# Attention weights: the exponential moved behind the transpose, the mask added in PSUM, the denominators taken by TensorE

**Profile.** How to read it: one execution, slowest core, us unless ns; L and a number is a source line. 1 busy time by engine, 2 the same in 40 slices (tenths; PEclk the granted TensorE clock), 3 DMA queues, 4 the chain that set the end, 5 groups by cost and what they waited for, 6 DMA issues and landing times. The chain is left out here.

```text
span 6441.3 us, 78281 instructions
## 1 busy us (share of the span) xinstructions
PE 4846.4 (75%) x20996; PEld 2368.4 (37%) x20996; DVE 4591.2 (71%) x17033; ACT 3136.1 (49%) x5068; POOL 593.1 (9%) x519
## 2 busy tenths in 40 slices
PE   6488887876488648866586787688638877885999
PEld 5344443343134223432243344234313433442444
DVE  2222228997899779978897899799969997997000
ACT  1011115774377437744475577467626764774000
POOL 0000001110011101101010111011001101110000
PEclk8788885565566556655565556556655665565999
DMA  2211010000000000000000000000000000001211
GB/s 92 116 40 40 40 43 2 2 3 19 1 2 3 19 1 2 3 19 2 1 3 20 2 3 3 19 2 3 17 4 2 3 16 5 2 2 60 83 66 59
DMA packets 67571, 132.75 MB, mean 21 GB/s; under 512 B 22829, under 2 KB 44993, under 8 KB 61410
## 3 DMA queue, kind: packets, MB, share of 16 engines
q1 hardware_dynamic: 36198, 80.74, 3.5%
q10 hardware_dynamic: 30876, 46.65, 2.0%
HBM read 82.53 MB, written 44.83 MB: 20 GB/s over the span
## 5 line engine op out<-in xcount | busy, mean ns | idle before, releaser
L932 ACT ACTIVATE junk<-gap,thr 128x512 bf16<-128x512 f32 (+14 forms) x1440 | 1802.8, 1252 | 832.4 <-DVE thr L1030 818.5
L823 PE MATMUL at_ps_s<-at_kt,at_qt 32*128 32x512 f32 (+3 forms) x2560 | 1974.9, 929 | 140.9 <-DVE gap L997 97.7
L823 PEld LDWEIGHTS at_ps_s<-at_kt,at_qt 32*128 32x128 f32 x2560 | 727.4, 308 | 991.7 <-issue 754.4
L806 POOL TENSOR_SCALAR gap<-gap,row_max 128x1792 f32<-128x1792 f32 (+15 forms) x512 | 592.3, 1173 | 4342.3 <-DVE row_max L1003 2678.4
L841 PE MATMUL at_ps_t<-at_id_sb,prob 128*128 128x128 f32 x4352 | 988.5, 382 | 0.0
L853 PE MATMUL at_ps_o<-pt,v_sb 128*32 128x128 f32 x8704 | 598.7, 360 | 518.0 <-ACT pt L920 511.2
L1043 DVE MAX8 cand<-near 128x8 f32<-128x128 f32 (+20 forms) x5280 | 937.0, 252 | 4.4
L920 ACT ACTIVATE pt<-at_ps_t 128x512 f32<-128x512 f32 x1088 | 629.0, 592 | 610.3 <-PE at_ps_t L841 609.1
L997 DVE TENSOR_SCALAR_CACHE_REDUCE gap<-at_ps_s 128x1024 f32<-128x1024 f32 (+7 forms) x768 | 693.2, 903 | 259.0 <-PE at_ps_s L827 198.4
L841 PEld LDWEIGHTS at_ps_t<-at_id_sb,prob 128*128 128x128 f32 x4352 | 712.3, 196 | 192.0 <-issue 177.4
L1134 DVE SCALAR_TENSOR_TENSOR prob<-gap,cut,prob 128x512 f32<-128x512 f32 (+14 forms) x480 | 652.3, 1414 | 109.0 <-DVE flag L1097 87.3
(11 more groups left out here) (164 smaller groups left out, 3616.4 us busy)
## 6 DMA issues: line engine op xcount, KB each, us to landing
qk_d<-qk SPq DMA_DIRECT2D x16, 1024.0 KB, 3.9
xin<-x SPq DMA_DIRECT2D x16, 512.0 KB, 3.9
xt_d<-xt ACTq DMA_DIRECT2D x16, 512.0 KB, 2.7
h_xt<-xt_d ACTq DMA_DIRECT2D x4, 2048.0 KB, 14.0
w_sb<-wqk SPq DMA_DIRECT2D x8, 1024.0 KB, 6.8
at_kt<-qk_d SPq DMA_DIRECT2D x8, 1024.0 KB, 5.3
at_qt<-qk_d SPq DMA_DIRECT2D x8, 1024.0 KB, 7.4
at_d<-ot ACTq DMA_DIRECT2D x128, 64.0 KB, 1.6
```

Source lines behind the costliest of these rows:

```text
L806: nc.gpsimd.tensor_scalar(gap[:, s % 3, r, 0:n], gap[:, s % 3, r, 0:n], -1.0, row_max[:, s % 2, r:r + 1], ALU.mult, ALU.add).then_inc(gap_ ...
L823: mm = pe.matmul(ps_s[:, ch % 2, k:k + w], qt[rows, q0:q0 + P], kt[rows, k0 + k:k0 + k + w], start=True, stop=not diagonal, skip_group_che ...
L932: nc.scalar.activation(junk[:, 0:N], gap[:, s % 3, r, 0:N], ACT.Sign, bias=thr[:, s % 3, r:r + 1], scale=-1.0, accum_out=sums[:, s % 2, n, ...
```

**Starting point.**

| what | before |
|---|---|
| median of three runs | 6442.14 us |
| the profiled execution's span | 6441.3 us |
| TensorE matmul busy (PE) | 4846.4 us, 75% |
| TensorE weight load busy (PEld) | 2368.4 us, 37% |
| VectorE busy (DVE) | 4591.2 us, 71% |
| ScalarE busy (ACT) | 3136.1 us, 49% |
| GpSimd busy (POOL) | 593.1 us, 9% |

**Computes.**

```python
qr, kr = apply_rope(q, cos, sin), apply_rope(k, cos, sin)      # q: 32 heads, k and v: 8, repeated 4 times
draft = einsum('bhqd,bhkd->bhqk', qr, kr) + causal
num_remain = max(min(Sq, 128), Sq - int(Sq * 0.9))             # 205
_, draft_indices = top_k(draft, num_remain)
mask = full((B, H, Sq, Sq), neg); mask at draft_indices = 0; mask = where(causal_future, neg, mask)
scores = einsum('bhqd,bhkd->bhqk', qr, kr) / sqrt(32) + mask
attn = softmax(scores, axis=-1)
out = einsum('bhqk,bhkd->bhqd', attn, v)                       # then @ Wo.T
```

**Change tried.** The exponential pass over `gap`, the buffer `prob`, and the VectorE pass `keep` are gone. GpSimd makes a bf16 mask (BIG where the gap is above the cut, else 0). TensorE turns the gaps themselves and adds the turned mask by a product with the bf16 identity in the same PSUM region. ScalarE's read of the turned block is now exp(-x) and no copy. Four more products per block, with a weight tile of ones, sum the denominators into the columns beside the output, and VectorE takes their reciprocal there; the small transpose and the small product that spread the inverse over the partitions are gone. `gap` has four sizes of buffer in turn instead of three equal ones, and the mask has two.

```diff
                 for r in range(R):
-                        mm = pe.transpose(ps_t[:, b % 2, bass.ts(r, P)], prob[:, s % 2, r, bass.ts(j, P)], id_sb[:])
+                        at = ps_t[:, b % 2, bass.ts(r, P)]
+                        mm = pe.transpose(at, gap_of(s, r, plan.keys[s])[:, bass.ts(j, P)], id_sb[:])
+                        if plan.search[s]:
+                            mm = pe.matmul(at, mask_of(s, r, plan.keys[s])[:, bass.ts(j, P)], idb_sb,
+                                           start=False, stop=True, skip_group_check=True)
...
-                        mm = pe.matmul(ps_o[HD * r:HD * (r + 1), 0:P], v_sb[:, j], pt[:, b % 2, bass.ts(r, P)],
-                                       start=(j == 0), stop=(j == plan.tile[s]), skip_group_check=True)
+                        pe.matmul(ps_o[HD * r:HD * (r + 1), 0:P], v_sb[:, j], pt[:, b % 2, bass.ts(r, P)],
+                                  start=(j == 0), stop=(j == plan.tile[s]), skip_group_check=True)
+                    for r in range(R):
+                        mm = pe.matmul(ps_o[HD * r:HD * (r + 1), P:2 * P], ones[:], pt[:, b % 2, bass.ts(r, P)],
+                                       start=False, stop=(j == plan.tile[s]), skip_group_check=True)
...
-                    nc.scalar.activation(pt[:, b % 2], ps_t[:, b % 2], ACT.Copy).then_inc(pt_ready, 1)
+                    nc.scalar.activation(pt[:, b % 2], ps_t[:, b % 2], ACT.Exp, scale=-1.0).then_inc(pt_ready, 1)
...
-                    nc.scalar.activation(prob[:, s % 2, r, 0:N], gap[:, s % 3, r, 0:N], ACT.Exp, scale=-1.0, **sums_too).then_inc(exp_ready, 1)
...
-                    V.scalar_tensor_tensor(prob[:, s % 2, r, 0:N], gap[:, s % 3, r, 0:N], cut[:, s % 2, r:r + 1],
-                                           prob[:, s % 2, r, 0:N], ALU.is_le, ALU.mult,
-                                           accum_out=den[:, s % 2, r:r + 1]).then_inc(kept_ready, 1)
...
+                def make_masks(s):
+                    n = plan.keys[s]
+                    pool.wait_ge(cut_ready, PRIMED + SE * g + plan.search0[s] + 1)
+                    ...
+                    for r in range(R):
+                        nc.gpsimd.tensor_scalar(mask_of(s, r, n), gap_of(s, r, n), cut[:, s % 2, r:r + 1],
+                                                BIG, ALU.is_gt, ALU.mult).then_inc(mask_ready, 1)
+                turn_to_gaps(0)
+                for k in range(NB + 1):
+                    if k + 1 < NB:
+                        turn_to_gaps(k + 1)
+                    if 0 <= k - 1 < NB and plan.search[k - 1]:
+                        make_masks(k - 1)
...
                 def read_scores(s, piece):
                     r, k0, n, ch = piece
                     dve.wait_ge(scores_ready, PRIMED + CH * g + ch + 1)
+                    if s < 4:
+                        dve.wait_ge(pt_turned, PRIMED + BL * g)
+                    else:
+                        dve.wait_ge(pt_turned, PRIMED + BL * g + plan.block0[s - 3])
...
+                    step(V.reciprocal(rden[:], ps_o[:, P:2 * P]))
+                    V.tensor_tensor(ot[:, s % 2], ps_o[:, 0:P], rden[:], ALU.mult).then_inc(out_ready, 1)
```

More of the change, by code:

```diff
@@ L672, in __init__, with attention_program @@
         self.n = len(self.tile)
-def attention_program(nc, qk_d, vt_d, stat_d, at_d, ident, ident_bf, causal_bf, bits, ranks, floors, head_rows_d):
+        widest = lambda first, slots: max(self.tile[first::slots]) + 1
+        self.gap0 = [R * P * n for n in before([widest(i, 4) for i in range(4)])]
+        self.mask0 = [R * P * n for n in before([widest(i, 2) for i in range(2)])]
+def attention_program(nc, qk_d, vt_d, stat_d, at_d, ident, ident_bf, causal_bf, bits, ranks, floors):
     plan = Plan()
@@ L691, in attention_program @@
         guess = sb("guess", [P, 2, T, R])
-        gap = sb("gap", [P, 3, R, S])
-        prob = sb("prob", [P, 2, R, S])
+        gaps = sb("gap", [P, plan.gap0[4]])
+        masks = sb("mask", [P, plan.mask0[2]], BF16)
         near = sb("near", [P, S])
@@ L704, in attention_program @@
         floor_sb = sb("floor_sb", [P, 2])
-        ones = sb("at_ones", [P, 1])
+        ones = sb("at_ones", [P, HD])
         part_max = sb("part_max", [P, R, 2])
@@ L718, in attention_program @@
         bad = sb("bad", [P, R])
+        found_cut = sb("found_cut", [P, R])
         flag = sb("flag", [1, R + 1], I32)
@@ L723, in attention_program @@
         f_count = sb("f_count", [P, 1])
[L724 to L728, removed]
+        rden = sb("rden", [P, P])
         ot = sb("ot", [P, 2, P])
@@ L746, in attention_program @@
         probed = sem("probed")
-        exp_ready = sem("exp_ready")
-        kept_ready = sem("kept_ready")
+        cut_ready = sem("cut_ready")
+        mask_ready = sem("mask_ready")
         bad_ready = sem("bad_ready")
@@ L755, in attention_program @@
         out_ready = sem("out_ready")
[L756 to L760, removed]
         ot_stored = [sem("ot_stored0"), sem("ot_stored1")]
@@ L765, in attention_program, with gap_of, mask_of @@
         block = ctx.enter_context(nc.Block("attention"))
+        def gap_of(s, r, n):
+            base = plan.gap0[s % 4] + r * plan.keys[s]
+            return gaps[:, base:base + n]
+        def mask_of(s, r, n):
+            base = plan.mask0[s % 2] + r * plan.keys[s]
+            return masks[:, base:base + n]
         def pieces(s):
@@ L784, in _ @@
             for dst, src in ((id_sb, ident), (idb_words, ident_bf), (cz_words, causal_bf), (bits_sb, bits), (rank_sb, ranks),
-                             (floor_sb, floors), (head_rows, head_rows_d)):
+                             (floor_sb, floors)):
                 sp.dma_start(dst[:], src).then_inc(consts_in, 16)
@@ L799, in _, with turn_to_gaps @@
             with pool.Fori(0, G) as g:
-                for s in range(NB):
+                def turn_to_gaps(s):
                     n = plan.keys[s]
@@ L804, in _ @@
                     for r in range(R):
-                        nc.gpsimd.tensor_scalar(gap[:, s % 3, r, 0:n], gap[:, s % 3, r, 0:n], -1.0,
+                        nc.gpsimd.tensor_scalar(gap_of(s, r, n), gap_of(s, r, n), -1.0,
                                                 row_max[:, s % 2, r:r + 1], ALU.mult, ALU.add).then_inc(gap_ready, 1)
+                def make_masks(s):
+                    n = plan.keys[s]
+                    pool.wait_ge(cut_ready, PRIMED + SE * g + plan.search0[s] + 1)
+                    if s >= 2:
+                        pool.wait_ge(pt_turned, PRIMED + BL * g + plan.block0[s - 1])
+                    else:
+                        pool.wait_ge(pt_turned, PRIMED + BL * g)
+                    pool.sem_inc(pool_turns)
+                    for r in range(R):
[7 more added lines that the diff above has]
+                        make_masks(k - 1)
         @block.tensor
         def _(pe):
-            pe.wait_ge(consts_in, PRIMED + 16 * 7)
+            pe.wait_ge(consts_in, PRIMED + 16 * 6)
             pe.wait_ge(ones_ready, PRIMED + 1)
@@ L834, in turn_block @@
                         if j == 0:
-                            pe.wait_ge(kept_ready, PRIMED + R * SE * g + R * plan.search0[s] + R)
+                            pe.wait_ge(mask_ready, PRIMED + R * SE * g + R * plan.search0[s] + R)
                     elif j == 0:
-                        pe.wait_ge(exp_ready, PRIMED + R * NB * g + R * s + R)
+                        pe.wait_ge(gap_ready, PRIMED + R * NB * g + R * s + R)
                     pe.wait_ge(pt_ready, PRIMED + BL * g + (b - 1 if b >= 2 else 0))
                     for r in range(R):
-                        mm = pe.transpose(ps_t[:, b % 2, bass.ts(r, P)], prob[:, s % 2, r, bass.ts(j, P)], id_sb[:])
+                        at = ps_t[:, b % 2, bass.ts(r, P)]
[3 more added lines that the diff above has]
+                                           start=False, stop=True, skip_group_check=True)
                     mm.then_inc(pt_turned, 1)
@@ L870, in blocks @@
                         scores(*piece)
[L872 to L881, removed]
                 def raise_flag(s):
@@ L885, in raise_flag @@
                     pe.wait_ge(bad_ready, PRIMED + n + 1)
-                    pe.matmul(ps_x[0:1, 0:R], ones[:], bad[:], start=True, stop=True).then_inc(flag_ready, 1)
+                    pe.matmul(ps_x[0:1, 0:R], ones[:, 0:1], bad[:], start=True, stop=True).then_inc(flag_ready, 1)
                 pe.wait_ge(qk_in, PRIMED + 32 * g + 32)
@@ L894, in _ @@
                     if 0 <= k - 2 < NB:
-                        turn_inverse(k - 2)
                         blocks(k - 2, block_runs(k - 2)[0], ahead[:2])
-                        spread_inverse(k - 2)
                         ahead = ahead[2:]
@@ L903, in _ @@
                     if 0 <= k - 1 < NB and plan.search[k - 1]:
-                        if k >= 2:
-                            pe.wait_ge(share_ready, PRIMED + NB * g + k - 1)
                         raise_flag(k - 1)
@@ L914, in _, with exp_block @@
```

(44 more changed lines are left out.)

**After the run.** New time over old: 1.1784, so slower.

The changed kernel takes 7,589.64 us (median of 4 runs, 7577.78 to 7596.43) against 6,443.05 us of the kernel before in the same runs: a ratio of 1.1784, interval 1.1766 to 1.1802. That is 1,147 us more, outside the predicted range, and slower where faster was forecast.

What follows compares the result with a forecast made beforehand. VectorE bounds attention before, TensorE after: 4,850 us scaled by 0.58/0.70 to 4,020, with 8 fillings and drainings of some 100 us each, gives 4,800 for attention instead of about 4,930, so 6,320 us in all; range 6,000 to 6,650.

Steps and rivals of the forecast that it cites:

- GpSimd gains a pass of about the length of the one it has, but neither engine is the bound.: Attention stage: GpSimd's new mask pass takes about as long as its existing pass; neither ScalarE nor GpSimd sets the time.
- The VectorE pass is nearly all on the path, and some 600 us would go.: Attention stage: removing VectorE's 652 us masking multiply would, if VectorE alone decided, bring the kernel near 5,850 us.
- TensorE becomes the bound, and its clock decides.: Attention stage: TensorE at 4,640 to 5,070 us overtakes VectorE at about 3,690 us, so its granted clock sets the time.
- The sum for TensorE: TensorE's attention work: 3,712 us plus 599 for products with ones, 430 to 860 for mask products, less about 100.
- The direction of the clock: TensorE's granted clock rises from 0.58 to about 0.70 in the steady part, scaling 4,850 us to 4,020 us.
- The way to the other side: Rival: granted clock stays near 0.60, TensorE paces the steady part, about 6,650 us; chance of slower overall 0.38.
- the 430 to 860 us forecast for the mask's products: TensorE's 4,320 added bf16 mask products, partly hidden behind the transposes, estimated at 100 to 200 ns each.

**Why the prediction was wrong.**

The main cause: the mask pass on GpSimd takes 4,473 ns per instruction, and TensorE cannot turn a batch before its four masks are there. With the same pass done by multiply and add (masks of zeros, everything else kept; called the quick mask pass below) it takes 1,472 ns and the kernel took 6,484.2 us; with the comparison of the changed kernel on VectorE it took 6,458.6 us. Both stand against 7,589.6 us. So the slow form of that pass makes 1,105 of the 1,147 us. The gain that was forecast beside it did not come either, as the second step below tells.

**"GpSimd gains a pass of about the length of the one it has, but neither engine is the bound."** This step failed, and it decided the outcome. The length was taken from the turning pass (1,174 ns), same tiles and one column operand, but that one multiplies and adds. The new one compares and multiplies and took 3.8 times as long. Subtract with maximum took 4,474 ns, a single comparison 4,183 ns, multiply with comparison 4,156 ns, subtract with multiply 4,271 ns; multiply with add, in the same place, 1,216 ns. A float32 output changed nothing (4,468 ns). One mask took 7,739 ns at 2048 columns and 1,142 at 256, the turning pass 1,980 and 478: a slope of (7,739 - 1,142) / 1,792 = 3.7 ns per column against (1,980 - 478) / 1,792 = 0.84 ns. The Trainium skill, "GPSIMD Engine Reference", section 4.1 "Engine selection", says of add, multiply and maximum that on GpSimd the one-input work runs roughly at line rate. This case's trace agrees for multiply-and-add (1,174 ns in the mean, no slower than VectorE's masking pass over nearly the same tiles with 1,414 ns) and disagrees for subtract with maximum and subtract with multiply (4,474 and 4,271 ns). And even an engine that is busy for 36% of the span can be the bound: the four masks of a batch stand in the path from the cut to the first turned block, 30.9 us for a batch of 2048 keys, and TensorE stood idle for them for 1,394 us in all (141 us with the quick mask pass).

**The VectorE pass is nearly all on the path, and some 600 us would go.** This failed too. VectorE's busy time fell by 415 us in the changed kernel and by 512 us with the quick mask pass (4,591.2 to 4,079.6), less than the 652 us of the pass, mostly because the new reciprocal over 128 columns takes 122.5 us where the old one took 22.8. And that kernel took 6,484 us, no less than the 6,443 us before. The masking pass used to run while TensorE and ScalarE finished the last quarter of an older batch; with it gone VectorE waits there: its idle time before the score reads rose from 259 us in the kernel before to 584 us with the quick mask pass, 339 of them for turned blocks, and it waited 229 us before the new reciprocal where it had waited 58 us for the output products: 496 us more in all. For cover speaks the kernel with the comparison on VectorE, which puts 361 us of work back in its place: the waits for turned blocks and before the reciprocal were 84 and 143 us, and the kernel was no slower (6,458.6 us), though it also spares GpSimd the pass (TensorE's idle time for masks went from 141 to 90 us). The wait for turned blocks is a new one as well. TensorE now reads the gaps to the end, so the score reader has to wait for it before it fills that buffer again, which it did not before. No run gave `gap` more buffers, so what this new wait costs beside the lost cover is not shown. When that quarter was turned earlier, ahead of the small product that raises the bisection flag and no longer behind it, the wait moved to the mask: TensorE idle for 678 us, and the kernel took 6,591 us. With the quarter moved, and the mask pass and all waits for it left out as well, but all of TensorE's products kept, the time was 6,152.6 us. So a pass of 652 us was work of a busy engine and at the same time cover for a chain of others; at most the part not covered could be gained.

**"TensorE becomes the bound, and its clock decides."** The sum for TensorE was near, the verdict was not. In the kernel with the quick mask pass TensorE was busy for 3,854 us of the 5,100 us window at a granted clock of 0.68, where 4,020 us at 0.70 was forecast. (The forecast had put the work a little too high: 3,854 x 0.68 / 0.58 is about 4,520 us, where 4,640 to 5,070 was forecast at 0.58.) But leaving the added products out brought only 89 us (6,395.2 us), while the granted clock fell to 0.59 and made the products left slower (the score products took 1,967.5 us in place of 1,818.5); and with all of them kept and the waits of the chain gone the kernel took 6,152.6 us. A busy sum below the length of the stage does not make a bound; what bound was the order of the waits.

**The direction of the clock** was right: 0.58 before, 0.63 in the changed kernel, 0.68 with the quick mask pass. What it was worth is not shown; no run changes it alone.

**The way to the other side** was named as a granted clock that stays near 0.60, with 6,650 us. The changed kernel did come out slower, but by another mechanism: the slow GpSimd pass had no price in the prediction.

What stays open: why, of the forms tried, GpSimd is quick at multiply-and-add only, and how the gain from 6,484 down to 6,153 us divides between the chain's two ends, since the mask pass was never removed with the old order kept; that run also relieved GpSimd of the pass itself.

**What to carry to other kernels.**

Price a GpSimd pass by a row of the same operations, and not only of the same shape: here the operation pair was a factor of 3.8. Where a pass stands between two engines that wait for each other, most of its length counts, whatever the engine's busy share: 1,447 us less of it on GpSimd took 1,105 us off the time. Before counting a removed pass as gain, ask what other engines finish while it runs, and which buffer a new reader now holds longer: removing VectorE's 652 us here came with 496 us more of waits.

**What the runs showed of the hardware that was not expected.**

- GpSimd's tensor-scalar instruction showed two groups of speeds (slopes between 256 and 2048 columns): 0.84 ns per column for multiply-and-add, 3.4 to 3.7 ns for the others tried, whatever the output type, the order of operands or the number of operations. The same comparison and product on VectorE took 814 ns in the mean, on GpSimd 4,473 ns.
- VectorE's masking against the threshold (two SBUF inputs, the tile `near`) got longer beside the long GpSimd instructions, though nothing in it was changed. The first line is of the kernel before, the second of the changed one (instructions that write the tile; min, median and max ns):

```profile
L1039 DVE SCALAR_TENSOR_TENSOR near<-gap,thr x472: 483/1415/2352, 1011.2 to 5890.3; 128x768 f32<-128x768 f32 x16, 128x1536 f32<-128x1536 f32 x16, 128x1920 f32<-128x1920 f32 x16, 128x1152 f32<-128x1152 f32 x16
```

```profile
L1039 DVE SCALAR_TENSOR_TENSOR near<-gap,thr x466: 483/1488/5444, 1006.9 to 6998.7; 128x768 f32<-128x768 f32 x16, 128x1536 f32<-128x1536 f32 x16, 128x1920 f32<-128x1920 f32 x16, 128x1152 f32<-128x1152 f32 x16
```

  The maximum rises from 2,352 to 5,444 ns, the group's busy time by 80 us (678.7 us in the kernel with the quick pass, 758.9 us in the changed one). The Trainium skill, "SBUF — State Buffer", section "Who interferes with whom", says that a VectorE instruction with two SBUF inputs contends with a GpSimd instruction that reads SBUF. The trace agrees in direction; no run here isolates it. With the quick pass these VectorE instructions were not longer than before, while GpSimd's own masks took 1,472 ns in the mean, against 1,216 ns for the same operations behind a slow mask.
- A float transpose and a bf16 product in turn overlap much. The two groups' busy times add up to 2,160.5 us (1,141.5 and 1,019.0, quick mask pass), but counted together, without the overlap, they are 1,203.7 us, where the transposes alone took 988.5 us. By the granted clocks of 0.68 and 0.58 that is about 1,410 us at the old clock (an estimate), some 420 us more, at the low end of the 430 to 860 us forecast for the mask's products.
